# One 8-core recurrent language-model layer: operand rows loaded in two groups, with the dt rows' transfers between them

## The edit

Two groups of eight steps, with the dt rows between.

`rows0` becomes `rows0a`, which loads steps 0 to 7 of the half, and `rows0b`, which loads steps 8 to 15 and counts on a semaphore of its own. On SyncE the order is now rows0a, decay0, rows0b, decay1. PE waits for rows0b at step 8 of each unit but the first. Each of the eight transfers of the half becomes two of half the size; the bytes stay the same. The first unit's loading is as it was.

```diff
@@ -78,8 +78,8 @@
 
 
 
-SP_LATE = {"hi": 12, "mid": 12, "lo": 16, "hi_dt": 17, "mid_dt": 17, "lo_dt": 17, "rows0": 20, "decay0": 22,
-           "decay1": 24}
+SP_LATE = {"hi": 12, "mid": 12, "lo": 16, "hi_dt": 17, "mid_dt": 17, "lo_dt": 17, "rows0a": 20, "decay0": 20,
+           "rows0b": 20, "decay1": 24}
 SP_NEXT = {"rows1": 6}
 POOL_EARLY = {"gather": 0, "rs1": 25, "hres0": 26, "hres1": 26, "rs2": 28}
 POOL_LATE = {"w": 12, "r1_xb0": 17, "r1_xb1": 17, "cl0": 19, "cl1": 19, "lo_xb0": 20, "lo_xb1": 21, "r1_dt": 22,
@@ -267,6 +267,7 @@
         dts_written = [[sem(f"dts_written_{par}_{h}") for h in range(T2)] for par in ("even", "odd")]
         first_rows = [sem(f"first_rows_{i}") for i in range(2)]
         rl_loaded = [sem(f"rl_loaded_{h}") for h in range(T2)]
+        rl_rest_loaded = sem("rl_rest_loaded")
         decay_rows = [[sem(f"decay_rows_{par}_{h}") for h in range(T2)] for par in ("even", "odd")]
         decay1_rows = [sem(f"decay1_rows_{h}") for h in range(T2)]
         zeroed_rows = sem("zeroed_rows")
@@ -565,7 +566,8 @@
             steps = {name: write_part(name) for name in parts} | {
                 "hi_dt": write_decay(0, HI, "act", "hi_dt"),
                 "mid_dt": write_decay(1, MID, "act", "mid_dt"), "lo_dt": write_decay(2, LO, "pool", "lo_dt"),
-                "rows0": load_rows(0)} | {f"decay{h}": load_decay(h) for h in range(T2)}
+                "rows0a": lambda n: load_rows(0)(n, q1=Q // 2),
+                "rows0b": lambda n: load_rows(0)(n, q0=Q // 2, loaded=rl_rest_loaded)} | {f"decay{h}": load_decay(h) for h in range(T2)}
             LATE = by_slot(SP_LATE, steps)
             NEXT = by_slot(SP_NEXT, {"rows1": load_rows(1)})
             for name in parts:
@@ -1567,6 +1569,8 @@
                     pe.wait_ge(first_rows[T // FIRST_Q], READS * 16)
                 elif t % Q == 0 or T == 2 * FIRST_Q:
                     pe.wait_ge(rl_loaded[t // Q], rl_count(m))
+                elif m and t == Q // 2:
+                    pe.wait_ge(rl_rest_loaded, rl_count(m - 1))
                 pe.wait_ge(h_done, step_done(T - 1))
                 for g in range(PH):
                     for e in range(HALVES):
```

## What the kernel has to compute

```python
# attention branch, per batch row; D = 256 channels, N = 64 states
xn = _layernorm(x, ln_g, ln_b)
x_main, z = jnp.split(jnp.einsum('bsd,ed->bse', xn, W_in), 2, axis=-1)
x_conv = jax.nn.silu(causal_conv4(x_main, conv_w) + conv_b)
A = -jnp.exp(A_log)
dt = jax.nn.softplus(jnp.einsum('bsd,ed->bse', x_conv, W_dt) + b_dt)
Bm = jnp.einsum('bsd,nd->bsn', x_conv, W_B)
Cm = jnp.einsum('bsd,nd->bsn', x_conv, W_C)

def step(h, inp):
    dt_t, xc_t, B_t, C_t = inp
    A_bar = jnp.exp(A * dt_t[..., None])
    h = A_bar * h + xc_t[..., None] * B_t[:, None, :]
    y_t = jnp.einsum('bdn,bn->bd', h, C_t) + xc_t * Dp
    return (h, y_t)
...
y = jnp.einsum('bsd,ed->bse', ys * jax.nn.silu(z), W_out)
```

## Baseline

| | |
|---|---|
| time, median of 3 runs | 754.88 us (754.8 to 799.86) |
| the profiled execution's own time | 750.12 us |
| span of its slowest core | 748.3 us (cores: 739.5 to 748.3) |
| PE, VectorE, ScalarE, GpSimd busy | 86%, 84%, 67%, 70% of the span |
| granted clock of PE, mean of the core | 0.950 |
| HBM traffic | 22.40 MB read, 19.40 MB written |
| RM and LS transfers | 144.0 KB and 72.0 KB each |
| dt-row transfers (DTR0, DTR1) | 16.0 KB and 48.0 KB each |

### Profiler output for the unedited kernel

One profiled execution on the slowest core, in us unless ns is written; L12 is line 12 of the kernel. 1 busy time (PEld: TensorE's weight loads), 2 busy tenths in 40 slices (PEclk: granted clock), 3 DMA queues, 4 the chain that ended last, 5 costly groups with the idle time before them and its releaser, 6 DMA issues. The chain is left out here.

```text
span 748.3 us, 15709 instructions; the slowest of 8 cores (739.5 to 748.3 us)
## 1 busy us (share of the span) xinstructions
PE 643.4 (86%) x5106; PEld 335.4 (45%) x5106; DVE 627.6 (84%) x1331; ACT 501.2 (67%) x833; POOL 526.0 (70%) x682
## 2 busy tenths in 40 slices
PE   1628868798988999899989999899989999889998
PEld 0413412243544544444544445444554455334567
DVE  6337898899998999799898999899889996898751
ACT  1335865577775878488776878588767877556832
POOL 3265598767986699667987699768977696666630
PEclk9967986799999999999999999999999999989999
DMA  6353224310444024420444024411344034400000
GB/s 157 94 134 67 37 64 88 59 29 4 111 65 77 1 65 84 63 43 2 110 66 77 1 64 90 73 29 32 89 63 67 1 93 79 73 6 2 1 15 15
DMA packets 59697, 42.88 MB, mean 57 GB/s; under 512 B 26144, under 2 KB 55056, under 8 KB 58088
## 3 DMA queue, kind: packets, MB, share of 16 engines
q1 hardware_dynamic: 56224, 36.81, 25.4%
q10 hardware_dynamic: 2880, 4.56, 2.2%
q0 software_dynamic: 512, 0.53, 0.5%
HBM read 22.40 MB, written 19.40 MB: 56 GB/s over the span
## 5 line engine op out<-in xcount | busy, mean ns | idle before, releaser
L749 POOL TENSOR_TENSOR V<-AR,HR 128x256 f32<-128x256 f32 x510 | 403.7, 799 | 150.6 <-DVE HR L1268 87.7
L1268 DVE TENSOR_TENSOR HR<-V,U 128x256 f32<-128x256 f32 x512 | 212.0, 414 | 47.1 <-PE U L1575 20.2
L811 ACT ACTIVATE AR<-DT,ACOL 128x512 f32<-128x512 f32 x255 | 172.5, 685 | 45.1 <-PE DT L1598 43.2
L1286 DVE TENSOR_TENSOR HR<-V,U 128x512 f32<-128x512 f32 x256 | 173.6, 678 | 0.1
L1623 PE MATMUL Y<-HR,CS 128*32 128x256 f32 x2048 | 155.4, 403 | 0.0
L811 ACT ACTIVATE DT<-DT,ACOL 128x512 f32<-128x512 f32 x143 | 94.8, 663 | 86.1 <-PE DT L1602 81.4
L1575 PE MATMUL U<-RM,LS 32*128 32x256 bf16 x1024 | 104.1, 282 | 29.0 <-DVE HR L1268 26.5
L1598 PE MATMUL DT<-DTR,SEL 128*128 128x512 bf16 x255 | 101.4, 404 | 22.5 <-DMA DTR<-rows_x 12.2
L1602 PE MATMUL DT<-DTR,SEL 32*128 32x512 bf16 x255 | 100.7, 399 | 9.7 <-ACT AR L811 9.2
L811 ACT ACTIVATE ER<-DT,ACOL 128x512 f32<-128x512 f32 x112 | 76.9, 686 | 41.4 <-PE DT L1602 37.3
L1276 DVE TENSOR_TENSOR V<-DT,HR 128x512 f32<-128x512 f32 x143 | 97.3, 680 | 5.2 <-ACT DT L811 5.1
(11 more groups left out here) (154 smaller groups left out, 825.9 us busy)
## 6 DMA issues: line engine op xcount, KB each, us to landing
RM<-rows_x SPq DMA_DIRECT2D x60, 144.0 KB
LS<-rows_b SPq DMA_DIRECT2D x60, 72.0 KB
rows_x<-HI SPq DMA_DIRECT2D x16, 192.0 KB, 2.3
rows_x<-MID SPq DMA_DIRECT2D x16, 192.0 KB, 2.3
rows_x<-LO SPq DMA_DIRECT2D x16, 192.0 KB, 2.3
W<-in_w ACTq DMA_DIRECT2D x2, 1024.0 KB, 8.6
rows_b<-HI SPq DMA_DIRECT2D x16, 96.0 KB, 2.1
rows_b<-MID SPq DMA_DIRECT2D x16, 96.0 KB, 2.2
```

The costliest lines, as they stand in the source:

```text
L749: tt(V[:, 0, cols], AR[:, T % A_RING, cols], HR[:, (t - 1) % H_RING, 0, cols], ALU.mult).then_inc(v_pool_done, 1)
L811: return nc.scalar.activation(dst, src, func, **kw)
L1268: tt(HR[:, T % H_RING, 0, cols], V[:, 0, cols], u_bank(T, 0)[:, cols], ALU.add).then_inc(h_pool_done if g == 0 else h_done, 1)
L1286: tt(HR[:, t % H_RING, 1], V[:, 1], u_bank(T, 1)[:, :], ALU.add).then_inc(h_done, 1)
```

## On the chip

New time over old: 0.9844, so faster.

The changed kernel takes 738.75 us (median; 737.36 to 740.42), against 754.84 us before. The ratio is 0.9844, 95% interval 0.981 to 0.9877: 1.6% faster. The quotient of the two medians would be 0.979, but they rest on four runs each, one of them slow (799.86 us before), so this text goes by the ratio, which compares fast executions alone. In the series of the experiments the kernel before took 751.0 to 753.8 us in the median. The measured 738.75 us lies in the predicted range of 738 to 753, close to its fast end; the ratio on the 754.88 us of before gives 743.1 us, close to the predicted 745.

What follows compares the result with a forecast made beforehand. The prediction held the kernel bound by its 256-step recurrence, where a PE wait stops all engines. Up to 15 us at seven borders, taken as 10 for returning waits, gave 755 - 10 = 745 us, range 738 to 753.

Steps and rivals of the forecast that it cites:

- The wait and its removal: At borders between units, PE's waits for dt rows, 12.2 us in seven over the run, would go nearly whole.
- 3.1 us from issue: Median landing of dt transfers, putting the dt rows there at about 221.2 us, before PE asks at 222.8.
- The cause of the removal: On SyncE's queue, dt rows stand behind 864 KB of operand rows; the change puts 432 KB of that behind them.
- What was added: On SyncE, eight more issues of about 0.4 us, 3.5 us a border, fit into its standstill from 218.1 to 222.95.
- The feared delay of later loads: Moved transfers and added issues delay the second half's loads; PE waits about a microsecond more per border: 762 us.
- The sum: Over the run, up to 7 x 2.15 = 15 us saved, taken as 10 us: 755 to 745 us, 1.3% faster.
- The discount: Part of the up to 15 us returns as other waits among engines 84 to 86% busy; 10 us taken.
- the 15 us: Upper limit of the saving: seven borders at VectorE's 2.15 us idle at the border shown.

## Afterwards

### Why the prediction was right, and where its account was not

**What set the gain.** The loss before was PE's wait for the dt rows at the borders between units, 11.2 us in six waits on the slowest core, and the change removed it. The table has all kernels, in order of when the last of the next unit's DTR0 transfers landed, counted from the issue of the last dt write (medians); PE asks for them at about 15.4 us. The waits are PE's at borders, for dt rows and operand rows together, in the mean of the eight cores of the traced execution.

| order of the transfers, largest RM transfer | dt rows landed, us | waits, us | ratio to before |
|---|---|---|---|
| 15 steps, 1 step, dt rows; 135 KB | 17.6 | 15.6 | 1.0109 |
| 15 steps and 1 step in turn, dt rows; 135 KB | 17.2 | 12.0 | 1.0011 |
| before: 16 steps, dt rows; 144 KB | 16.9 | 10.1 | 1 |
| 15 steps, dt rows, one step left out; 135 KB | 16.0 | 5.5 | 0.991 |
| two groups, dt rows, cut by step; 72 KB | 14.8 | 0.7 | 0.9869 |
| two groups, dt rows, cut by sequence pair; 72 KB | 14.8 | 1.0 | 0.9875 |
| RM in two groups, LS whole, dt rows; 72 KB | 14.7 | 0.4 | 0.9869 |
| the change: 8 steps, dt rows, 8 steps; 72 KB | 10.4 | 0 | 0.9844 |
| 8 steps, dt rows, the rest left out; 72 KB | 10.3 | 0 | 0.9847 |
| dt rows, 16 steps; 144 KB | 8.1 | 13.2 | 1.0031 |

The waits follow the landing, and the times follow the waits: the later past 15.4 us the rows land, the longer PE waits at the borders, and below it nearly all the gain is in. The 2 us of added waits at 17.2 us are within what the times can tell apart from before (interval 0.9982 to 1.004). The last row is the exception, since there the undivided operand rows come late instead.

**The wait and its removal: right.** The prediction took the seven waits of 12.2 us as the prize and said that they would go nearly whole. They did: on the slowest core one wait of 1.5 us is left, at the program's start. For the landing after the change the prediction took 3.1 us from issue, the median of all dt transfers; with 432 KB ahead of it the last of six took 2.0 us. One detail was misread: one of the seven was that one at the start (1.0 us), so six borders waited and not seven.

**The cause of the removal: enough, but not needed.** The prediction said that 432 KB would stand behind the dt rows and that this brings them in time. That effect exists: with equal transfer sizes it moves the landing from 14.8 to 10.4 us. It would also have been enough at the old pace of the queue: before, the first 432 KB of operand rows were done at 7.7 us and all 864 KB at 13.9 (packets of the traces), and 16.9 less these 6.2 us gives an estimated landing of 10.7 us. But it is not needed, and most of it lies past the point where it pays. With the rows split and all 864 KB still ahead of the dt rows, they land at 14.8 us and the kernel takes 742.2 us, ratio 0.9869; with the new order and undivided rows it is not faster, 756.3 us. What the prediction left out is that the cut itself makes the queue faster: halved RM transfers brought the dt rows 2.0 us sooner with the same bytes ahead and the dt rows issued 3 to 4 us later. 2.0 us is more than the 1.5 us by which they were late. What the order adds is margin: it removes the waits of 0.2 to 0.8 us that the split alone leaves at some borders. The intervals of the two (0.983 to 0.9908 and 0.981 to 0.9877) overlap, so a difference in time between them is not shown.

**Why order alone fails.** There are two deadlines at a border, the dt rows' and, four to five us later, the first operand rows'. Undivided, one of the two loads is late whichever goes first: dt rows by 1.5 us, or, with the dt rows first and the sixteen steps undivided behind them, operand rows by 2 to 4 us (18.1 us in seven waits on the slowest core). The prediction weighed the first deadline only; the second group is what takes half of the rows off the second one, as they are wanted eight steps later.

**What in the cut does it.** It is not the length of the contiguous runs (halved transfers with the old 8 KB runs: 740.5 us, with the very packets of before), not their number (sixteen transfers with the large ones kept: 760.0 us), not the pace of posting (the same, spread over twice the time: 754.5 us). Leaving LS undivided at 72 KB cost nothing (740.7 us). By elimination it is the size of the RM transfer: at 135 to 144 KB, 15 or 16 KB for each of nine partitions, the queue is slow, at 72 KB it is not. Where between them it turns was not tried, and why the chip treats them so is open: the runs show the dependence and no mechanism.

**What was added: right.** Eight more issues a border, 3.8 us at the one shown, fit into SyncE's idle time; with the second group, its transfers and its wait left out, the kernel takes 738.4 us, the same. The feared delay of later loads did not come.

**The sum: right in sign, a little short.** It was up to 15 us, discounted to 10 for waits that would return elsewhere. The ratio says 0.0156 x 753 = 11.7 us, the spans 748.3 - 737.7 = 10.6, against 11.2 us of border waits on the slowest core; in the mean of the cores the span fell by 9.1 us (744.1 to 735.0) and the waits by 10.1. The two raw medians stand 16.1 us apart, from few runs. So about 1 us at most returned; VectorE's wait for the RM and LS product even fell, from 20.2 to 17.2 us on core 3. The discount was the term that was too large, and the 15 us came from counting seven borders at the 2.15 us of the one shown, where six waited, 1.9 us on average. The two errors partly cancel, which is luck; PE's own total less its wait at the start, 11.2 us, was the better estimate.

**Ring order and transfer size.** Before, dt rows behind 864 KB in undivided transfers needed 8 to 11 us from issue to landing, and in the changed kernel, behind 432 KB, 2 to 4 us; the 56 added transfers added 26648 - 26144 = 504 packets under 512 B, nine each, as many as the partitions that they load. The Trainium skill, DMA: Bandwidth & Descriptors, section Queues, rings and completion order, says that a transfer is split across up to 16 engines and that each consumes its descriptors in ring order. The traces fit both. The same page of the Trainium skill, section Rules for kernel authors, advises to coalesce many small transfers into one large. Here the measurement went the other way: RM transfers of 72 KB brought the dt rows 2.0 us sooner than those of 144 KB, and the measurement decides.

### What to carry to other kernels

Read from the trace when a late transfer landed and when it was asked for, on a clock common to both kernels: a change pays only up to the point where the two meet, and what is beyond is margin. When a change does two things, ask what each does alone before crediting the one that it was drawn up around; here the cut alone was enough, and the order, which was thought to do it, added margin. Where one queue feeds two deadlines, cut the load whose rows are used one after another, and put the other deadline's rows at the cut.

### What the runs showed of the hardware

- A queue that loads nine partitions at a time drained the same 864 KB about 1.6 us sooner (last packet done at 12.3 us against 13.9), and the dt rows behind them 2.0 us sooner (landed at 14.8 us against 16.9), with transfers of 72 and 36 KB than with 144 and 72 KB, whether cut by step or by sequence pair, and 72 KB for LS did no harm (14.7 us).
- The issue of such a transfer took 0.32 us on cores 0, 2, 4 and 6 and 0.42 us on cores 1, 3, 5 and 7 (medians 315 to 319 and 418 to 421 ns), before the change, after it and in every experiment. It is no mark of a kernel, and it can be taken for one when the slowest core changes between two profiles.
